# Turned tokens of the first stage written in the order of the value products, with work moved between engines at two stage ends

**Profiler page.** How to read it: one execution, slowest core, us unless ns; L and a number is a source line. 1 busy time by engine, 2 the same in 40 slices (tenths; PEclk the granted TensorE clock), 3 DMA queues, 4 the chain that set the end, 5 groups by cost and what they waited for, 6 DMA issues and landing times. The chain is left out here.

```text
span 481.2 us, 17209 instructions
## 1 busy us (share of the span) xinstructions
PE 416.3 (87%) x6743; PEld 341.1 (71%) x6743; DVE 287.5 (60%) x1298; ACT 287.7 (60%) x677; POOL 143.4 (30%) x208
## 2 busy tenths in 40 slices
PE   5999996878978879889875899999999659979994
PEld 3677774667867768678763688788888544369993
DVE  2832121666877878788675476877767857611333
ACT  3534434766767677577654667677677126657662
POOL 8196794110101101011000244243342159700000
PEclk9999998799999999999895999999999969989998
DMA  8854554845646445546400010101101154000332
GB/s 232 212 135 151 185 180 142 189 106 115 144 107 145 113 109 141 121 107 157 104 5 0 3 41 26 44 22 44 44 22 45 44 184 188 1 0 6 127 131 90
DMA packets 81192, 47.65 MB, mean 99 GB/s; under 512 B 22162, under 2 KB 76882, under 8 KB 80866
## 3 DMA queue, kind: packets, MB, share of 16 engines
q1 hardware_dynamic: 79778, 45.97, 34.7%
q0 software_dynamic: 1344, 0.70, 0.9%
HBM read 29.34 MB, written 17.08 MB: 96 GB/s over the span
## 5 line engine op out<-in xcount | busy, mean ns | idle before, releaser
L795 ACT ACTIVATE probs<-probs,negmax 128x140 f32<-128x140 f32 x256 | 83.9, 399 | 37.2 <-DVE negmax L737 37.2
L737 DVE CUSTOM_DVE_ANT_0 probs<-ps_s,bias_tab 128x140 f32<-128x140 f32 x256 | 59.6, 299 | 8.9 <-PE ps_s L648 8.9
L609 POOL COPY probs_rest<-probs 128x80 f32<-128x80 f32 x64 | 16.2, 253 | 149.5 <-ACT probs L795 149.5
L648 PE MATMUL ps_s<-k_map,q_map 32*32 32x140 f32 x2048 | 40.2, 303 | 6.9 <-PEq L250 3.4
L672 PE MATMUL ps_o<-v_main,main_t 124*32 124x33 f32 x2048 | 33.9, 196 | 13.1 <-issue 13.1
L920 POOL TENSOR_SCALAR expo<-expo 128x512 f32<-128x512 f32 x15 | 22.3, 1486 | 75.9 <-ACT relu L1032 75.9
L672 PEld LDWEIGHTS ps_o<-v_main,main_t 124*32 124x32 f32 x2048 | 32.0, 110 | 14.6 <-issue 14.5
L745 DVE COPY main_t<-ps_key 124x512 f32<-124x512 f32 x32 | 22.1, 691 | 30.8 <-PE ps_key L690 30.1
L690 PE MATMUL ps_key<-ident,probs 128*124 128x128 f32 x256 | 36.3, 287 | 2.5 <-issue 2.5
L648 PEld LDWEIGHTS ps_s<-k_map,q_map 32*32 32x32 f32 x2048 | 24.7, 106 | 17.9 <-issue 8.6
L405 PEld LDWEIGHTS ps_v<-wn,x_t 128*128 128x128 f32 x128 | 32.3, 324 | 5.8 <-issue 3.4
(11 more groups left out here) (170 smaller groups left out, 1047.6 us busy)
## 6 DMA issues: line engine op xcount, KB each, us to landing
v_main<-v_windows SPq DMA_DIRECT2D x32, 528.0 KB, 3.9
v_windows<-v_tok SPq DMA_DIRECT2D x32, 132.0 KB
res<-in_x SPq DMA_DIRECT2D x16, 256.0 KB, 5.4
t_map<-res SPq DMA_DIRECT2D x16, 256.0 KB, 2.3
chunked<-t_map SPq DMA_DIRECT2D x2, 2048.0 KB, 10.0
out<-res SPq DMA_DIRECT2D x7, 512.0 KB, 2.7
v_windows<-v_tok SPq DMA_DIRECT2D x32, 99.0 KB
v_rest<-v_windows SPq DMA_DIRECT2D x128, 16.5 KB, 3.2
```

The source lines that it names most:

```text
L648: last = nc.tensor.matmul(ps_s[h][j * Q:(j + 1) * Q, g * KEYS:(g + 1) * KEYS], q_map[hd, at, n * QR:(n + 1) * QR, :].rearrange("p r c -> p ...
L737: nc.vector.tensor_tensor_reduce(out=probs[:, n % 2, g, h, :], in0=ps_s[h][:, g * KEYS:(g + 1) * KEYS], in1=bias_tab[:, rows, g, h, :], sc ...
L795: nc.scalar.activation(probs[:, n % 2, g, h, :], probs[:, n % 2, g, h, :], ACT.Exp, bias=negmax[:, n % 2, g, h:h + 1], scale=-1.0)\
```

**Starting point.**

| | before |
|---|---|
| time, median of 3 runs | 481.51 us (481.02 to 485.94) |
| profiled execution, its own time | 482.99 us |
| its span in the profile | 481.2 us |
| mean granted TensorE clock | 0.952 |
| TensorE products busy (share of the span) | 416.3 us (87%) |
| TensorE weight loads busy | 341.1 us (71%) |
| VectorE busy | 287.5 us (60%) |
| ScalarE busy | 287.7 us (60%) |
| GpSimd busy | 143.4 us (30%) |

**Computes.**

```python
# layer 0: 7x7 neighbourhood attention, 4 heads of 32
qkv = _gn(x) @ w_qkv + b_qkv                 # group norm, 32 groups
attn = softmax(q * SCALE . k_window + bias)  # 49 neighbours of each token
x = x + (attn . v_window) @ w_proj + b_proj
# layer 1, tokens in rows
t = t + linear_attention(layernorm(t))       # elu + 1 features, causal sums
Wx = batchnorm(layernorm(t) @ W.T)
y_s = sigmoid(Wx_s + y_(s-1) @ V.T)          # a scan over 4096 tokens
t = t + y
```

**Patch.**

- ScalarE copies a turned group to `x_t` so that every fourth token lies side by side: it reads PSUM at a step of 4 elements and writes densely. The value products then load dense weights. The query and key products read their columns at a step of 128 elements, so that their results come out in the order of tokens as before.
- The five weight matrices of layer 1 are turned and copied after group 8 of the projections instead of behind the last one, and ScalarE's table of exponentials is loaded at group 4 instead of at the stage's end.
- The stores of the last group's values are issued in the next stage, behind the first load of windows; the value buffers live on into that stage.
- GpSimd adds the residual's bias in four stretches between its other work, instead of one group before and 15 behind the table of biases.
- In the last stage ScalarE normalises one tile of every even group in GpSimd's place; its loop over groups is written out.
- The branch that is not taken is written with loops (not shown).

```diff
@@ -180,15 +180,32 @@
             wp = sb("wp", [128, C])
             VS = 3
             v_rest = sb("v_rest", [NH * REST, VS, NB, VC])
+
+            VT = 4
+            v_tok = sb("v_tok", [128, VT, TG, VC])
             v_stored = [[sem(f"v_stored{b}{i}") for i in range(4)] for b in range(B)]
             v_border_set = sem("v_border_set")
             v_cleared = sem("v_cleared")
             bp_in = sem("bp_in")
             wp_in = sem("wp_in")
 
+            def store_values(sp, g):
+
+
+                b, s, r = g // GB, g % VT, PAD + g % GB * GR
+                for src, j, c, n in ((v_tok[0::2, s, :, :], 1, PAD, TG),
+                                     (v_tok[1::2, s, :, :], 1, PAD + TG, TG),
+                                     (v_tok[1::2, s, TG - PAD:TG, :], 2, 0, PAD),
+                                     (v_tok[0::2, s, 0:PAD, :], 0, KC - PAD, PAD)):
+                    to = v_windows[b, j, r, :]
+                    sp.dma_start(bass.AP(to.tensor, to.offset + c * VC,
+                                         [[KC * VC, GR], [HP * KC * VC, NB], [1, n * VC]]),
+                                 src.rearrange("p t c -> p (t c)")).then_inc(v_stored[b][s], 16)
+
             with ExitStack() as stage:
                 sb = tensors(stage)
                 pb = banks(stage)
+
                 x_t = sb("x_t", [128, B * T])
                 gm = sb("gm", [128, 128])
                 wqkv = sb("wqkv", [128, 3 * C])
...
@@ -289,19 +303,9 @@
                         sp.dma_start(beta_c[:], column(beta)).then_inc(weights1_in, 16)
                         sp.dma_start(wp[:], w_proj).then_inc(wp_in, 16)
 
-
-
-                        jump = [[KC * VC, GR], [HP * KC * VC, NB]]
-                        for g in range(NG):
+                        for g in range(NG - 1):
                             sp.wait_ge(v_out, g + 1)
-                            b, s, r = g // GB, g % VT, PAD + g % GB * GR
-                            for src, j, c, n in ((v_tok[0::2, s, :, :], 1, PAD, TG),
-                                                 (v_tok[1::2, s, :, :], 1, PAD + TG, TG),
-                                                 (v_tok[1::2, s, TG - PAD:TG, :], 2, 0, PAD),
-                                                 (v_tok[0::2, s, 0:PAD, :], 0, KC - PAD, PAD)):
-                                to = v_windows[b, j, r, :]
-                                sp.dma_start(bass.AP(to.tensor, to.offset + c * VC, jump + [[1, n * VC]]),
-                                             src.rearrange("p t c -> p (t c)")).then_inc(v_stored[b][s], 16)
+                            store_values(sp, g)
 
                     @block.gpsimd
                     def _(pool):
@@ -320,6 +324,18 @@
                                 nc.gpsimd.memset(k_map[:, b, PAD:PAD + H, edge], 0.0).then_inc(k_border_set, 1)
                         nc.gpsimd.memset(v_rest[:], 0.0).then_inc(v_cleared, 1)
 
+
+                        def add_bias(g):
+                            pool.wait_ge(transposed, g + 1)
+                            t = slice(g * TG, (g + 1) * TG)
+                            nc.gpsimd.tensor_tensor(res[:, t, :], res[:, t, :],
+                                                    bp[:].unsqueeze(1).broadcast_to([128, TG, C]), ALU.add)\
+                                .then_inc(bias_added, 1)
+
+                        pool.wait_ge(bp_in, 16)
+                        for g in range(9):
+                            add_bias(g)
+
                         pool.wait_ge(rpb_placed, 16)
                         for i in range(QR):
                             for j in range(QC):
@@ -328,20 +344,14 @@
                                     toeplitz[at:at + 1, :, :].rearrange("p h (a b) -> p h a b", a=KR),
                                     rpb_pad[:, PAD - i:PAD - i + KR, QC - 1 - j:QC - 1 - j + KC].unsqueeze(0))\
                                     .then_inc(toeplitz_in, 16)
+                        for g in range(9, 12):
+                            add_bias(g)
                         pool.wait_ge(toeplitz_in, 16 * Q)
                         for g in range(1, GBL):
                             pool.dma_start(toeplitz[g * Q:(g + 1) * Q], toeplitz[0:Q]).then_inc(toeplitz_spread, 16)
 
-
-                        def add_bias(g):
-                            pool.wait_ge(transposed, g + 1)
-                            t = slice(g * TG, (g + 1) * TG)
-                            nc.gpsimd.tensor_tensor(res[:, t, :], res[:, t, :],
-                                                    bp[:].unsqueeze(1).broadcast_to([128, TG, C]), ALU.add)\
-                                .then_inc(bias_added, 1)
-
-                        pool.wait_ge(bp_in, 16)
-                        add_bias(0)
+                        for g in range(12, 15):
+                            add_bias(g)
                         pool.wait_ge(mask_in, 16)
                         pool.wait_ge(toeplitz_spread, 16 * (GBL - 1))
 
@@ -355,7 +365,7 @@
                                                 bias_tab[:, :, :, 0].rearrange("p r c k -> p (r c) k"),
                                                 toeplitz[:, 0:1].broadcast_to([128, 6, KEYS]), ALU.add)\
                             .then_inc(bias_built, 1)
-                        for g in range(1, NG):
+                        for g in range(15, NG):
                             add_bias(g)
 
                     @block.tensor
@@ -392,7 +402,7 @@
                             if g % GB == 0:
                                 pe.wait_ge(folded, b * FOLDS + 1)
                             pe.wait_ge(xt_ready, g + 1)
-                            cols = x_t[:, g * G:(g + 1) * G]
+                            cols = x_t[:, g * G:(g + 1) * G].rearrange("p (i n) -> p n i", i=TG)
                             if g > 0:
                                 pe.wait_ge(q_out, g)
                             nc.tensor.matmul(ps_q[:], wn[:, b, 0:C], cols, start=True, stop=True).then_inc(qk_mm, 1)
@@ -402,9 +412,17 @@
                             if g >= 2:
                                 pe.wait_ge(v_out, g - 1)
                             for i in range(TG):
-                                last = nc.tensor.matmul(ps_v[s][:, i, :], cols.rearrange("p (n i) -> p i n", i=TG)[:, i, :],
+                                last = nc.tensor.matmul(ps_v[s][:, i, :], cols[:, :, i],
                                                         wn[:, b, 2 * C:3 * C], start=True, stop=True)
                             last.then_inc(v_mm, 1)
+
+                        def turn_weights():
+                            pe.wait_ge(weights1_in, 16 * 9)
+                            pe.wait_ge(xt_ready, NG)
+                            for m in range(5):
+                                last = nc.tensor.transpose(ps_t[m // 4][:, m % 4 * 128:(m % 4 + 1) * 128],
+                                                           weights1[:, m, :], ident[:])
+                            last.then_inc(weights1_turned, 1)
 
                         pe.wait_ge(ident_in, 16)
                         for g in range(NG):
@@ -418,18 +436,15 @@
                                 average(1)
                             if g == 5:
                                 shift_biases(1)
-
-                        pe.wait_ge(weights1_in, 16 * 9)
-                        for m in range(5):
-                            last = nc.tensor.transpose(ps_t[m // 4][:, m % 4 * 128:(m % 4 + 1) * 128],
-                                                       weights1[:, m, :], ident[:])
-                        last.then_inc(weights1_turned, 1)
+                            if g == GB:
+                                turn_weights()
 
                     @block.scalar
                     def _(act):
                         def copy_x(g):
                             act.wait_ge(transposed, g + 1)
-                            nc.scalar.activation(x_t[:, g * G:(g + 1) * G], ps_t[g % 2][:], ACT.Identity)\
+                            nc.scalar.activation(x_t[:, g * G:(g + 1) * G].rearrange("p (i n) -> p i n", i=TG),
+                                                 ps_t[g % 2][:].rearrange("p (n i) -> p i n", i=TG), ACT.Identity)\
                                 .then_inc(xt_ready, 1)
 
                         def root(b):
@@ -452,6 +467,13 @@
                                                  ps_k[:].rearrange("p (h w) -> p h w", w=W), ACT.Identity,
                                                  bias=bqk_n[:, b, 1:2]).then_inc(k_out, 1)
 
+                        def copy_weights():
+                            act.wait_ge(weights1_turned, 1)
+                            nc.scalar.activation(weights1_t[:, 0:4, :].rearrange("p m c -> p (m c)"), ps_t[0][:],
+                                                 ACT.Copy)
+                            nc.scalar.activation(weights1_t[:, 4, :], ps_t[1][:, 0:128], ACT.Copy)\
+                                .then_inc(weights1_ready, 1)
+
```

(77 more changed lines are left out.)

**Effect.** New time over old: 1.0317, so slower.

The changed kernel took 504.89 us (median; 495.5 to 507.49) against 481.69 us: slower, ratio 1.0317 with a 95% interval of 1.0242 to 1.0393. The ratio leaves out two runs of 507 us, but in a second set of four runs every one took 506.6 to 507.7 us (ratio 1.0425, interval 1.0373 to 1.0477), so the long time is the kernel's own.

The account below looks back on a forecast made before the run. The prediction took TensorE, which never waits in the first stage's projection loop, as the bound where most of the change acts. It summed 481.5 + 25 (stepped reads less dense value loads) - 2.5 (gains) to about 504 us, range 468 to 511.

Parts of the forecast that it names:

- the stepped reads less the dense value loads: First stage's projection loop: net 1.3 us a tile slower, up to 1.7; 21 to 27 us over 16 tiles, summed as 25.
- the gains: Savings outside the projection loop, table load at the first stage's end and last stage's normalisation: 2.5 us in the sum.
- The step costs the moving operand: Query and key products: step of 128 elements lengthens a pass from 0.43 to 1.07 us, four passes 2.56 us more.
- The value loads became dense: Value products in the projection loop: eight weight loads in 0.9 us instead of 2.14, 1.26 us less a tile.
- The normalisation of the last stage: GpSimd gives a quarter of its 24 normalisations to ScalarE: 4.9 us saved at most, about 2 us expected.
- The table load of 1.28 us: First stage's end: the load leaves it, counted as a gain against the slowdown.
- ScalarE's stepped read of PSUM: First stage's start: ScalarE's stepped PSUM reads may cost 1 us.
- The strongest rival: Projection loop: stepped moving reads stream at full rate, tile 2.6 to 2.9 us, kernel about 468; faster by over 1%: 0.26.

**Why the prediction came out right, and where its sum was wrong.**

Main cause: two costs of about the same size in the first stage. The query and key products, reading their columns at a step of 128 elements, lengthened a group of projections from 3.46 to 4.38 us although the value loads had become dense, 14.7 us over 16 groups; and GpSimd's earlier additions kept VectorE's short operations waiting, which began the projections 7.6 us later (28.9 us instead of 21.2) and in long runs held them up by 6.8 us more. The rest of the change gave a few us back. By the profile of a long execution (506.61 us): 7.6 + 14.7 + 6.8 = 29.1 us lost, 5.5 us gained in the other stretches, 23.6 us in the span (481.2 to 504.8). In the profile of a short one (495.5 us) the 6.8 us are missing and the span is 493.7 us.

- **The forecast of 504 us met the 504.89 us measured by luck, not by its sum.** It put 25 us down to the stepped reads less the dense value loads, which cost 14.7 (10.3 too much); it had nothing for VectorE behind GpSimd, which cost 14.4 in a long execution; and it put the gains at 2.5, which came to 5.5. The errors nearly cancelled. Against the short execution's 495.5 us the forecast is 8.5 us too high.
- **The step costs the moving operand: right in kind, too large in size.** The forecast took the factor of the stepped value weights (0.27 us a load against 0.11, about 2.4) for the moving columns, 1.07 us a pass. Measured: 0.87 us against 0.43, a factor of 2.0. With the queries and keys read densely from the same reordered copy a pass was at 0.43 us, a group at 2.61 us, and the kernel took 473.56 us: the step alone makes the passes longer. Against that group four stepped passes cost 1.77 us more (4.38 less 2.61) and not 2.56, and against the kernel before a group took 0.92 us more and not 1.3 to 1.7.
- **The value loads became dense as forecast**: seven in 0.88 us, about 0.11 us apart, where eight had taken 2.14.
- **GpSimd's new order was not priced at all.** That was the step left out of the sum: moving its additions of the bias forward was taken to cost nothing. Nine additions moved ahead (11.05 us without a break) into the time in which VectorE folds the group norm of the first batch; a product of one column, 0.16 us before, took 6.79 us and ended with the last addition. About 1.4 of the 7.6 us came behind that wait, at a granted clock of 0.50 instead of 1.00. With GpSimd's old order and the stepped reads the kernel took 489.06 us and began its projections at 21.6 us; with GpSimd's new order and the old order of tokens it took 492.37 us and began them at 28.8; with both undone 479.67 us. GpSimd is busy for 30% of the span, and a forecast that leaves it out treats its work as free to move; the rows to read were VectorE's that shared its time.
- **The gains: 2 to 3 us forecast.** The normalisation of the last stage gave 1.6 to 1.9 us (about 2 forecast). The table load of 1.28 us moved off the first stage's end gave nothing that the runs show. The next stage begins when the last engine has emptied its queue. Before, ScalarE with the load had done so at 80.3 us, but GpSimd with its 15 additions at 81.3 and SyncE with the stores at 81.4. With both causes undone GpSimd again came last (81.1 us, VectorE 78.5), and the stretch from the last query product to the attention's first scores was 6.9 us instead of 7.1. It was 4.7 in the changed kernel, where VectorE came last (101.3) and GpSimd had long been done, and just as much with the stepped reads and GpSimd's old order (94.0 against 82.1): there the projections end too late for GpSimd to matter. The end of the kernel gave 3.3 us (4.5 to 1.2), not forecast: what the change touches there is the branch that is not taken, now written with loops. That this is the reason is inferred, and no run undid it alone.
- **ScalarE's stepped read of PSUM was feared to cost 1 us: it cost nothing**, a median of 597 ns a copy before and after.
- **The strongest rival, that moving reads run at full rate whatever their step, failed**: a stepped pass took twice a dense one. Its price for a group at full rate, 2.6 us, was right: with queries and keys read densely a group took 2.61.

Between runs the stretch from the first scores to the last stage varied from 305.8 to 310.4 us over all profiles, more than several of these gains; its cause stays open.

**What to carry to other kernels.**

Price a stepped operand by its own kind: here a stepped moving column cost twice, a stepped weight column 2.4 times a dense one, and an order of turned tokens is best chosen by which operand has more columns to read (2,048 of four passes against 1,024 of eight value loads a group). Before moving work of GpSimd, read which VectorE operations fall in its new time: a short operation with two operands in SBUF that lies on the path can wait through a whole run of GpSimd's instructions; here one of 0.16 us took 6.79. And before pricing work moved off a stage's end, read which engine empties its queue last there.

**What the runs showed of the hardware.**

VectorE's waits were not for one GpSimd instruction. In the changed kernel the one-column product that began at 15.69 us outlasted five additions of some 1.2 us and ended with the last; in the long execution the wait of 8.27 us ran across three additions and into the table's. Which operations waited can be read off the same stretches: products of two columns in SBUF, a copy of 128 x 128 within SBUF (10.64 us, in the changed kernel with the old order of tokens) and a scaling of the weights (2.63 us instead of 0.41). Others did not: the statistics of 512 columns beside the nine additions kept their 0.69 us, a reciprocal of one column its 0.17 us, and the sum of PSUM and SBUF that makes the values its 0.69 us, before the change, inside 18.45 us of additions:

```profile
59.39 18.45 POOL L339 TENSOR_TENSOR res<-res,bp 128x512 f32<-128x512 f32 x15
...
63.85 0.69 DVE L528 TENSOR_TENSOR v_tok<-ps_v,bv_n 128x512 f32<-128x512 f32 x1 [2.77 <-PE ps_v L405]
```

The Trainium skill, page "SBUF — State Buffer", section "SBUF: two separate sides", describes a pair of ports that VectorE and GpSimd share, locked for a whole instruction by whichever starts first, and names VectorE's operations with two SBUF inputs or in a two-port mode as the ones that need it. The traces agree for the products of two SBUF columns, which waited, and for the statistics and the sum from PSUM, which did not; in which mode the copy and the scaling ran no row shows. By the section a wait ends with the one instruction that holds the ports; here it went on over several (6.79 us against 1.2 us for one), and the measurement decides.

A stepped moving column took 1.7 ns (0.87 us for 512) and a stepped weight column 2.1 ns (0.27 us for 128) where dense ones took 0.84, all at a granted clock of 1.00. The stepped passes did not follow the clock. In the long execution of the changed kernel the granted clock was 0.50 (1.2 GHz) from 62.0 to 64.7 us, and query and key products still started 1.76 us apart, where at 1.00 it was 1.72:

```profile
62.11 1.93 PE L408 MATMUL ps_q<-x_t,wn 128*128 128x512 f32 x2
...
63.87 1.92 PE L411 MATMUL ps_k<-x_t,wn 128*128 128x512 f32 x2
```

Dense passes did follow it: in the kernel with the old order of tokens the two products started 1.70 us apart at 0.50 (60.29 to 61.99) and 0.86 at 1.00. So a stepped pass cost twice a dense one at the higher level and about the same at the lower one.

The Trainium skill, page "SBUF — State Buffer", section "Specifications (TRN2)", says that SBUF is read in lines of 16 bytes and wants two hits on a line for full bandwidth; steps of 16 bytes (weights) and of 512 bytes (moving columns) both touch a new line each time, and both were slower here.
